# A graph network of two layers: one tile of source rows in every sixteen chunks of layer 0 is picked by TensorE from rows that stay on chip

### What does this kernel compute?

```python
# 6250 nodes, 200000 edges sorted by dst, rows of 160 = 64 scalars + 32 vectors of 3
def layer0(x, attr, y, radial, ...):
    f_s, f_v = lin(x, W1) ; sc = lin(x, W_sc)                  # per node
    w = silu(radial @ fcW1 / sqrt(8)) @ fcW2 / sqrt(64)        # per edge, 192 weights
    xs, xv = f_s[src], f_v[src]                                # gather of rows
    edge = [wA*xs*y0, wD*(xv.y1)/sqrt(3), wB*xs*y1, wC*xv*y0]
    agg = segment_sum(edge, dst) / sqrt(10)
    angle = 0.1 * (agg_s @ W3) * attr / sqrt(96)
    return cos(angle) * sc + sin(angle) * lin(agg, W2)
def layer1(x, y, ...):                                         # gathers x[src], sums by dst,
    return x + relu(lin(segment_sum(messages, dst)))           # maps the sums
x = layernorm(x + layer0(x, ...))
x = layernorm(x + layer1(x, ...))
```

### What does the change do?

In layer 0 the last tile of every sixteenth chunk (13 chunks, from the 17th on) is no longer gathered. Its 128 source numbers are spread over a bank by one product, VectorE compares them with the node numbers in seven blocks of seven node tiles (one comparison in each even step), and TensorE multiplies each block with the float32 rows (seven products in each odd step) into a free part of the bank of the window; VectorE copies or adds each of the seven partial results and writes the last to the slot. For that the rows must stay whole through layer 0, so the results go to the place of `x`, by way of a tile `made_row`. The steps are unrolled sixteen times where they were unrolled four times. Besides, the last chunk weighs and sums only its two real tiles, the first chunk is weighed and spread ahead of the mixing of the maps (`take_mix`), and at the end of layer 0 the remaining rows are closed one by one within the loop over the remaining tiles.

```diff
+END_TILES = REAL_TILES - (NCH - 1) * CH
+PICK_BLOCKS = 7
+PICK_PIECES = NT // PICK_BLOCKS
...
+            names = sb("picked_names", [P, NCH // BODY_STEPS])
+            name_columns = sb("picked_columns", [P, P])
+            node_ids = sb("picked_ids", [P, NT])
+            match = sb("picked_match", [P, PICK_BLOCKS, P])
+            picked = sb("picked", [P, D])
...
+            spread_name = w_banks[:, 3, 512 - P:]
+            piece_bank = window[:, PROD:PROD + D]
...
-            laps = 1 if weighted else LAPS
-            runs = NCH // (laps * RING)
+            runs = NCH // BODY_STEPS
...
         def is_fetched(c, k):
-            return not weighted and k == FETCHED_TILE and RING <= c < NCH - 1 and c % SPAN_CHUNKS in FETCHED_AT
+            if weighted:
+                return k == FETCHED_TILE and c >= BODY_STEPS and c % BODY_STEPS == 0
+            return k == FETCHED_TILE and RING <= c < NCH - 1 and c % SPAN_CHUNKS in FETCHED_AT
+        def piece_taken(j, p):
+            if weighted and not isinstance(j, int) and p % 2 == 1 and p // 2 < PICK_PIECES:
+                return p // 2
+            return None
+        def piece_matched(j, p):
+            if weighted and not isinstance(j, int) and p % 2 == 0 and p // 2 < PICK_PIECES:
+                return p // 2
+            return None
...
                 for banks, tiles in (((0, 1), (0, 4, 1, 5)), ((2, 3), (6, 2, 3))):
...
+                    if fetch is not None and banks[1] == 3:
+                        pe.wait_ge(name_copied, fetch + 1)
+                        pe.matmul(spread_name, name_columns[:], keep["identity"][:], start=True, stop=True)
...
+            def pick_piece(n, j, q):
+                pe.wait_ge(window_added, n + 1)
+                pe.wait_ge(match_made, j * PICK_PIECES + (q + 1))
+                for b in range(PICK_BLOCKS):
+                    pe.matmul(piece_bank, match[:, b, :], keep["rows"][:, q * PICK_BLOCKS + b, :],
+                              start=(b == 0), stop=(b == PICK_BLOCKS - 1))
...
-                rows = [(k, product[:, h % 2, k, :] if weighted else gathered[:, h, k, :]) for k in range(CH)]
+                rows = [(k, product[:, h % 2, k, :] if weighted else gathered[:, h, k, :]) for k in range(tiles)]
...
             def step(c, i, h, j, p):
                 if weighted and not is_last(c, 1):
-                    make_weights(c + 1)
+                    make_weights(c + 1, j if p == 0 and not isinstance(j, int) else None)
                 if weighted and not is_last(c, 2):
                     make_hidden(c + 2, i, h + 2)
+                if piece_taken(j, p) is not None:
+                    pick_piece(pe.snap(passes), j, piece_taken(j, p))
                 sum_windows(c, i, h, j, p)
...
-            over_rest(act, begun, turn_out, take_results)
+            if_begun(act, begun, stored, close_row)
+            over_rest(act, begun, turn_out, take_results, close_row)
             act.wait_ge(transposed, NT + 2)
-            over_rest(act, stored, close_row)
...
+                    if piece == 0:
+                        nc.vector.tensor_copy(picked[:], piece_bank)
+                    elif piece is not None:
+                        place = gathered[:, 0, FETCHED_TILE, :] if piece == PICK_PIECES - 1 else picked[:]
+                        nc.vector.tensor_tensor(place, piece_bank, picked[:], ALU.add)
...
+            def match_blocks(q):
+                first = q * PICK_BLOCKS
+                nc.vector.tensor_tensor(
+                    match[:], spread_name.unsqueeze(1).broadcast_to([P, PICK_BLOCKS, P]),
+                    node_ids[:, first:first + PICK_BLOCKS].unsqueeze(2).broadcast_to([P, PICK_BLOCKS, P]),
+                    ALU.is_equal).then_inc(match_made, 1)
...
             if weighted:
-                take_mix()
-                weigh(0, 0, 0)
-            first_spread(0, 0)
+                weigh(0, 0, 0, 0, 0)
+            first_spread(0, 0)
+            if weighted:
+                take_mix()
...
                     if weighted:
-                        weigh(c + 1, i, h + 1)
+                        weigh(c + 1, i, h + 1, j, p + 1)
+                        if piece_matched(j, p) is not None:
+                            match_blocks(piece_matched(j, p))
                     first_spread(c + 1, h + 1)
-                sum_windows(c, h)
+                sum_windows(c, h, piece_taken(j, p))
```

More of the change, by code:

```diff
@@ L48 @@
 SPAN = FRONT * P
+END_TILES = REAL_TILES - (NCH - 1) * CH
+assert END_TILES == 2
 G = 7
@@ L88 @@
 PARTS = 2
+PICK_BLOCKS = 7
+PICK_PIECES = NT // PICK_BLOCKS
+assert PICK_PIECES * PICK_BLOCKS == NT
 ROW = NY * D
@@ L292, in _ @@
                 nc.vector.memset(keep[name][:, 0, :], 0.0)
+            nc.vector.memset(keep["made_row"][:], 0.0)
             for k, value in enumerate((ROUND, -ROUND, float(np.pi / 2), 1.0)):
@@ L408, in sum_over_edges @@
             angles = sb("angles", [P, 14])
+            names = sb("picked_names", [P, NCH // BODY_STEPS])
+            name_columns = sb("picked_columns", [P, P])
+            node_ids = sb("picked_ids", [P, NT])
+            lane = sb("picked_lane", [P, 2])
+            match = sb("picked_match", [P, PICK_BLOCKS, P])
+            picked = sb("picked", [P, D])
             end_s = sb("end_s", [MUL0, MUL0])
@@ L489, in sum_over_edges, with is_end, banks_in, marks_in @@
         NB = len(banks_of)
+        def is_end(c):
+            return isinstance(c, int) and c == NCH - 1
+        def banks_in(c):
+            return 1 if is_end(c) else NB
+        def marks_in(c):
+            return banks_in(c) + 1 if is_end(c) else NB
+        def tiles_in(c):
+            return END_TILES if is_end(c) else CH
         def node_counter(eng, name):
@@ L522, in over_chunks @@
         def over_chunks(eng, step):
-            laps = 1 if weighted else LAPS
-            runs = NCH // (laps * RING)
+            runs = NCH // BODY_STEPS
             with eng.Fori(0, runs - 1) as j:
[L527 to L530, removed]
+                for p in range(BODY_STEPS):
+                    step(j * BODY_STEPS + p, j * LAPS + p // RING, p % RING, j, p)
+            for p in range(BODY_STEPS):
+                step((runs - 1) * BODY_STEPS + p, (runs - 1) * LAPS + p // RING, p % RING, runs - 1, p)
         def is_last(c, ahead):
@@ L553, in rows_landed @@
                     return 16 * ((lap(i, h, RING) - 1) * CH + REAL_TILES - (NCH - 1) * CH)
-                return lap(i, h, RING) * (16 * CH)
+                j, p = j + p // BODY_STEPS, p % BODY_STEPS
+                return j * (16 * (LAPS * CH - (p % RING == 0))) + 16 * CH * (p // RING + 1)
             if isinstance(c, int) and c == NCH - 1:
@@ L686, in make_hidden, with make_weights @@
                           start=True, stop=True).then_inc(hid_ready, 1)
-            def make_weights(c):
+            def make_weights(c, fetch=None):
                 pe.wait_ge(hid_active, c + 1)
                 for banks, tiles in (((0, 1), (0, 4, 1, 5)), ((2, 3), (6, 2, 3))):
-                    if not (isinstance(c, int) and c == 0):
+                    if not (isinstance(c, int) and c == 0) and banks[0] < banks_in(c):
                         pe.wait_ge(w_used, (c - 1) * NB + (banks[1] + 1))
+                    if fetch is not None and banks[1] == 3:
+                        pe.wait_ge(name_copied, fetch + 1)
+                        pe.matmul(spread_name, name_columns[:], keep["identity"][:], start=True, stop=True)
                     for k in tiles:
@@ L698, in make_weights @@
                         at = k % FRONT * P
+                        if b >= banks_in(c):
+                            continue
                         mm = pe.matmul(w_banks[:, b, j * WNUM:(j + 1) * WNUM], hidden[part, at:at + P],
@@ L707, in _, with sum_window @@
             pe.reg_mov(extra, 0)
-            def sum_window(h, n, made, count):
+            def sum_window(h, n, made, count, tiles):
                 pe.wait_ge(window_added, n + 1)
                 pe.wait_ge(made, count)
-                rows = [(k, product[:, h % 2, k, :] if weighted else gathered[:, h, k, :]) for k in range(CH)]
+                rows = [(k, product[:, h % 2, k, :] if weighted else gathered[:, h, k, :]) for k in range(tiles)]
                 for k, row in rows:
@@ L725, in sum_windows @@
                 if weighted:
-                    sum_window(h, pe.snap(passes), w_used, (c + 1) * NB)
+                    sum_window(h, pe.snap(passes), w_used, c * NB + marks_in(c), tiles_in(c))
                 else:
-                    sum_window(h, pe.snap(passes), spread_ready, c + 1)
+                    sum_window(h, pe.snap(passes), spread_ready, c + 1, tiles_in(c))
                 lo, hi = bounds(pe, c)
@@ L731, in sum_windows @@
                     with pe.Fori(lo + WIN, hi + 1, WIN):
-                        sum_window(h, pe.snap(passes), more_spread, pe.snap(extra) + 1)
```

(87 more changed lines are left out.)

### What did one profiled run look like?

How to read it: one execution, slowest core, us unless ns; L and a number is a source line. 1 busy time by engine, 2 the same in 40 slices (tenths; PEclk the granted TensorE clock), 3 DMA queues, 4 the chain that set the end, 5 groups by cost and what they waited for, 6 DMA issues and landing times. The chain is left out here.

```text
span 3871.3 us, 78677 instructions
## 1 busy us (share of the span) xinstructions
PE 3448.6 (89%) x18807; PEld 2763.7 (71%) x18808; DVE 2827.7 (73%) x5554; ACT 603.2 (16%) x1944; POOL 2831.9 (73%) x3002
## 2 busy tenths in 40 slices
PE   5999899998999998998995998999998999989887
PEld 4656555555555555655665888888888888889887
DVE  3766666666666666666676888888888888888876
ACT  1122122121221221221222000000000000000000
POOL 3777777777777777777765777777777777777775
PEclk7999899999898989988897999999999999999998
DMA  8555444344434443444332343443333334343333
GB/s 262 151 143 149 140 111 105 106 111 106 109 106 106 111 111 99 111 111 107 103 98 62 100 101 96 101 101 96 101 97 100 101 97 104 97 100 101 97 96 90
DMA packets 335277, 425.27 MB, mean 110 GB/s; under 512 B 69153, under 2 KB 255041, under 8 KB 334737
## 3 DMA queue, kind: packets, MB, share of 16 engines
q0 software_dynamic: 144080, 247.64, 26.8%
q1 hardware_dynamic: 163312, 135.71, 11.6%
q10 hardware_dynamic: 27600, 38.33, 2.9%
HBM read 336.37 MB, written 85.03 MB: 109 GB/s over the span
## 5 line engine op out<-in xcount | busy, mean ns | idle before, releaser
L599 POOL DMA_INDIRECT gathered<-src_table,edge_src x1563 | 1478.1, 946 | 511.8 <-issue 473.7
L599 POOL DMA_INDIRECT gathered<-x_table,edge_src x1426 | 1348.7, 946 | 484.6 <-issue 429.6
L715 PE MATMUL window<-product,spread 128*128 128x320 f32 x3150 | 1021.7, 482 | 4.4 <-DVE spread L1052 3.3
L715 PEld LDWEIGHTS window<-product,spread 128*128 128x128 f32 x3150 | 645.8, 211 | 458.5 <-issue 248.8
L715 PE MATMUL window<-gathered,spread 128*128 128x160 f32 x3150 | 491.3, 309 | 113.5 <-DMA gathered<-x_table,edge_src 89.1
L1030 DVE TENSOR_TENSOR product<-w_banks,gathered 128x256 f32<-128x256 f32 (+1 forms) x896 | 342.7, 382 | 338.8 <-DMA gathered<-src_table,edge_src 320.6
L775 PE MATMUL fetch_bank_even<-row_parts,match 128*128 128x320 f32 x3381 | 539.0, 316 | 15.3 <-DVE match L1180 14.0
L715 PEld LDWEIGHTS window<-gathered,spread 128*128 128x128 f32 x3150 | 454.9, 196 | 136.2 <-issue 111.1
L775 PE MATMUL fetch_bank_odd<-row_parts,match 128*128 128x320 f32 x3332 | 527.8, 315 | 18.9 <-DVE match L1180 18.9
L699 PE MATMUL w_banks<-fc,hidden 64*128 64x192 f32 x3136 | 393.2, 353 | 160.3 <-DVE spread L1052 138.7
L775 PEld LDWEIGHTS fetch_bank_even<-row_parts,match 128*128 128x128 f32 x3381 | 505.5, 191 | 22.2 <-DVE match L1180 20.7
(11 more groups left out here) (139 smaller groups left out, 1872.6 us busy)
## 6 DMA issues: line engine op xcount, KB each, us to landing
slab<-total SPq DMA_DIRECT2D x452, 80.0 KB
total<-slab SPq DMA_DIRECT2D x450, 80.0 KB
sums<-total SPq DMA_DIRECT2D x98, 320.0 KB
gathered<-src_table,edge_src POOLq DMA_INDIRECT x1563
gathered<-x_table,edge_src POOLq DMA_INDIRECT x1426
total<-zeros ACTq DMA_DIRECT2D x55, 320.0 KB
total<-zeros SPq DMA_DIRECT2D x45, 320.0 KB
radial<-in_radial ACTq DMA_DIRECT2D x224, 32.0 KB
```

The source lines that it names most:

```text
L599: pool.indirect_dma_start(gathered[0:rows, h, k, :], None, table, bass.IndirectOffsetOnAxis(keep["src"][0:rows, t:t + 1], axis=0),).then_i ...
L715: mm = pe.matmul(window[:, 0:width], spread[:, h % 2, k, :], row, start=(k == 0), stop=row is rows[-1][1])
```

### How long did it take before?

| | |
|---|---|
| time, median of 3 runs (lowest to highest) | 3883.1 us (3882.37 to 3885.73) |
| the profiled execution | 3873.38 us, span 3871.3 us, mean granted TensorE clock 0.934 |
| busy in the span | TensorE 89%, VectorE 73%, GpSimd 73%, ScalarE 16% |
| busy and clock, 1000 to 1500 us (layer 0) | TensorE 457.8 us, VectorE 338.1 us, GpSimd 378.2 us of 500; clock 0.91 |
| busy and clock, 2400 to 3000 us (layer 1) | TensorE 546.7 us, VectorE 496.9 us, GpSimd 453.8 us of 600; clock 0.99 |

### What did the forecast say?

GpSimd's gathers were taken to bound layer 0. Thirteen fewer would save 16 us, half counted (about 7) because TensorE came out level, plus 9 us at the edges: 3867 us, range 3846 to 3915.

### Did it help?

Change in run time: +0.3%.

The changed kernel takes 3893.1 us (median of 20 runs, 3883.4 to 3912.9) against 3882.8 us (20 runs, 3880.7 to 3885.8) for the kernel before: a ratio of 1.003, 95% interval 1.002 to 1.004. It is slower by about 10 us, and its runs scatter over 30 us where those of before scatter over 5.

A forecast was written before the change was run, and what follows sets the result against it.

The forecast's parts named there:

- the sum: Layer 0, sixteen chunks on TensorE: 99 + 13 + 27 = 139 us, level with 138.8 us left to GpSimd.
- layer 0 is bound by GpSimd: Layer 0, 600 to 1800 us: gathers follow each other without a wait, 1.25 us a tile, 8.75 us a chunk.
- thirteen gathers less: Layer 0, GpSimd: leaving out thirteen gathers saves 13 x 1.25 = 16 us, if nothing else becomes the bound.
- TensorE's added products: Layer 0, TensorE: seven pieces of seven float32 products, 3.84 us a burst of seven products, 27 us a run.
- the step that failed: Layer 0, VectorE: seven comparisons, about 1.1 us each, and seven additions fit in its waits, 27 us a run.
- The way to a slower kernel that was named: Layer 0, TensorE: clock stays 0.91, sixteen chunks need over 143 us, kernel ends near 3915 us; chance of slower 0.26.
- The 9 us at the edges: First spread and between layers: GpSimd's 8.4 us wait and the 50 us gap shorten, 9 us for both.

### Why was the prediction wrong?

The time, 3893.1 us, lies within the stated range of 3846 to 3915 us, but on the side of the kernel before (3882.8 us) that was given a chance of 0.26. The main cause: unrolling the steps sixteen times made the body of layer 0 too long to be run again without loading code, and the sum had no term for that. At each of the twelve returns to its top VectorE sits idle for 4.2 to 4.9 us, TensorE runs dry behind it and its granted clock is at 0.50 for a while, and with the added products the two no longer make this up before GpSimd needs the slots. GpSimd's waits for slots in the body come to about 34 us beyond its ordinary gaps, 27 of them in the first 37 us after a return; that is the loss of 35 us in the gathers of layer 0, which were to become 16 us shorter and became 19 us longer. With VectorE's chunks laid out without a loop, and every pick kept, the kernel takes 3850.0 us where the kernel before takes 3876.0 on the same chip, a ratio of 0.994; with the loop it is 1.003. The return needs the products to do harm: the kernel before with its body unrolled sixteen times took 3875.7 us, and the changed kernel with its loop and one product in seven 3849.3 us. The Trainium skill, "Runtime: NRT & Kernel Launch", section "Instruction fetch mechanics", says that a taken branch whose target is not in the pages at hand forces a fetch before execution can go on; the 4.2 to 4.9 us and the 93 and 95 packets of code in 1200 us, where four unrolled chunks showed 7 and none, agree.

Point by point:

- That layer 0 is bound by GpSimd and that thirteen gathers less are worth 13 x 1.25 = 16 us: right. In the laid-out kernel GpSimd is gapless again behind the first filling of the slots, and the gathers of layer 0 took 1942.8 us against 1962.7 us in the kernel before with its body unrolled sixteen times: 16 us by the gathers, the rest mostly by the first filling of the slots.
- That TensorE's added products cost 27 us in a run of sixteen chunks: mis-sized. The burst of fourteen records that I read as 3.84 us "at the high clock" came right after 2.56 us of idle time (it stands in the row), and the granted clock from 2403.8 to 2407.8 us was 0.57. At full clock such a burst takes 2.17 us, so seven pieces cost 15 us and TensorE's sum is 99 + 13 + 15 = 127 us, not 139. By the right price TensorE had room, and the sum would have come out still faster, so this is not the step that failed. That the 139 us stand near the 141.6 us that a run took is luck.
- The step that failed is the one on VectorE: seven comparisons and seven additions in a run were taken to be all that the change adds to it, and to fit in the 27 us a run that it waits for gathered rows. In length they do fit: at 1.08 and 0.33 us each they are 10 us. But the sum left out what the longer body itself does to VectorE, 4.2 to 4.9 us more in each run. The diff shows the unrolling (from four chunks to sixteen), and no term of the sum stood for it. It also took each engine by itself, as if VectorE's waits were free room. In the changed kernel a run took 141.6 us, though VectorE was busy for 103 us of it and TensorE's work at full clock is 127 us: the two wait for each other by turns. Between 600 and 1800 us VectorE waited 139 us for TensorE, where it had been 38 us before.
- The way to a slower kernel that was named had the wrong agent. It had TensorE's granted clock stay at 0.91, so that a run would need over 143 us; the clock rose to 0.96 in 600 to 1800 us, and the kernel was slower all the same, since TensorE is slow just where VectorE has made it wait. A run took 141.6 us, where it was 140.0 before and 138.8 was to be reached, by another way.
- The 9 us at the edges: 6 of them were found. The wait between the layers fell by 6.0 us, the 8.4 us at the first filling of the slots became 2.5 + 2.4 + 0.8 us, and the first gather starts 2.6 us later (1.3 us in the laid-out kernel against the unrolled one on the same chip). 6.0 + (8.4 - 5.7) - 2.6 is 6 us in the profiled execution; which of the changes at the edges gave them was not taken apart.

The chain from VectorE's idle time to TensorE's lower clock to the late first piece is read from the timeline of the changed kernel; how much of the loss is the idle time itself, how much the lower clock behind it and how much the comparison in the same chain was not taken apart. Nor is the gain of the laid-out kernel the return's alone: VectorE also lost 49 us of small idle times in 1200 us there, 0.2 us before each chunk's 0/1 matrix and spread, which the kernel before has as well. That the return matters rests besides on where GpSimd's waits stand, right behind it. That the changed kernel's runs scatter from 3883 to 3913 us, while all kernels that keep GpSimd in front scatter by 3 to 6 us, fits a chain that sometimes makes up the lag and sometimes does not; it was not tested.

### What carries over to other kernels?

When a diff lengthens the body of a loop, give the return to its top a term of its own: look for packets on the instruction queues within the loop, and for idle time by "issue" (idle without a wait that the profile shows) at each return, and ask whether a wait covers it. A stall that is free while another engine sets the pace is no longer free once the slack that covered it is spent on added work: two costs that each fit can fail together. And before a burst is used as a price, look at the granted clock over exactly that burst.

### What did the runs show of the hardware?

The return from the end of sixteen unrolled chunks to their top costs VectorE 3.2 to 3.5 us without the picking code, with one packet of 8 KB on its instruction queue in the idle time, and 4.1 to 4.9 us with that code; in the changed kernel, at 4.2 to 4.9 us, two packets move in each. A return over four chunks shows no such idle time. Code laid out straight was loaded too (63 packets on VectorE's queue in 1200 us) and showed no idle time by "issue" of over 1 us before the products. Fourteen records of a float32 product of 128x128 by 128x160 took 2.17 us at a granted clock of 1.00 and 4.10 us at 0.50.
